# Unmasked attention: each block of value products in two halves of 256 queries, around a unit's max products

**Profile.** The page is one execution under the profiler, slowest core; times in us unless marked ns, Lnnn a source line. Parts: engine busy times, 40 slices in busy tenths (PEclk is TensorE's granted clock), DMA queues, the critical chain, the costliest instruction groups (busy, mean ns, idle before and its releaser), DMA issues. The chain is left out here.

```text
span 2535.6 us, 51754 instructions
## 1 busy us (share of the span) xinstructions
PE 1932.6 (76%) x15116; PEld 1017.1 (40%) x15116; DVE 1636.3 (65%) x3384; ACT 1273.4 (50%) x2501; POOL 502.6 (20%) x943
## 2 busy tenths in 40 slices
PE   2648888888888857499927579898988986639994
PEld 1402111111111136266615435555555554626662
DVE  5778888888888855644455465656566565664443
ACT  2637777777777742033314345555555544203331
POOL 1400000000000000466514400000000000035661
PEclk9969999999999995699968779999999999759997
DMA  6921111111111100411127811111111110041115
GB/s 181 298 62 45 40 43 40 42 40 42 41 42 41 32 0 1 80 43 42 42 80 232 252 50 56 53 53 55 52 54 53 55 51 10 0 74 40 43 42 148
DMA packets 158600, 168.09 MB, mean 66 GB/s; under 512 B 21759, under 2 KB 132095, under 8 KB 158510
## 3 DMA queue, kind: packets, MB, share of 16 engines
q1 hardware_dynamic: 149805, 148.96, 20.9%
q0 software_dynamic: 8704, 17.98, 2.8%
HBM read 89.38 MB, written 75.91 MB: 65 GB/s over the span
## 5 line engine op out<-in xcount | busy, mean ns | idle before, releaser
L898 DVE TENSOR_REDUCE Aa_neg_max<-Aa_p_max 128x2 f32<-128x1024 f32 x512 | 608.4, 1222 | 89.4 <-PE Aa_p_max L993 89.2
L966 ACT ACTIVATE Aa_probs<-Aa_p_sc 128x512 f32<-128x512 f32 x1024 | 558.8, 603 | 159.3 <-PE Aa_p_sc L1004 159.2
L623 ACT ACTIVATE Ba_probs<-Ba_p_sc 128x256 f32<-128x256 f32 (+3 forms) x512 | 217.6, 440 | 130.1 <-PE Ba_p_sc L687 116.6
L1016 PE MATMUL Aa_p_ctx<-Aa_probs,Aa_vs 128*9 128x512 f32 x2048 | 268.6, 596 | 11.3 <-ACT Aa_ctx_sb L957 11.1
L1004 PE MATMUL Aa_p_sc<-Aa_qs,Aa_ks 51*128 51x512 bf16 x1024 | 199.0, 385 | 102.3 <-ACT Aa_probs L966 102.3
L993 PE MATMUL Aa_p_max<-Aa_ks,Aa_qs 48*128 48x512 bf16 x1024 | 201.5, 391 | 61.1 <-DVE Aa_neg_max L898 34.2
L541 DVE TENSOR_REDUCE Ba_neg_max<-Ba_p_max 128x1 f32<-128x128 f32 (+3 forms) x512 | 217.7, 484 | 40.0 <-PE Ba_p_max L660 39.9
L535 DVE TENSOR_REDUCE Ba_neg_max<-Ba_p_max 110x3 f32<-110x399 f32 (+1 forms) x256 | 128.7, 503 | 175.3 <-PE Ba_p_max L651 175.3
L659 PE MATMUL Ba_p_max<-Ba_ks,Ba_qs 108*128 108x128 bf16 (+3 forms) x512 | 139.3, 312 | 58.8 <-DVE Ba_neg_max L541 33.1
L993 PEld LDWEIGHTS Aa_p_max<-Aa_ks,Aa_qs 48*128 48x128 bf16 x1024 | 49.8, 94 | 324.2 <-issue 142.3
L617 ACT ACTIVATE Ba_probs<-Ba_p_sc 110x512 f32<-110x512 f32 (+1 forms) x160 | 95.3, 597 | 160.8 <-PE Ba_p_sc L679 129.8
(11 more groups left out here) (356 smaller groups left out, 3708.2 us busy)
## 6 DMA issues: line engine op xcount, KB each, us to landing
Aa_ks<-k_rows SPq DMA_DIRECT2D x128, 96.0 KB
v_strips<-Bp_strips SPq DMA_DIRECT2D x16, 616.0 KB, 5.4
k_rows<-Bp_parts SPq DMA_DIRECT2D x16, 436.5 KB, 3.6
Ba_ks<-k_rows SPq DMA_DIRECT2D x32, 218.2 KB
q_rows<-Ap_parts SPq DMA_DIRECT2D x16, 384.0 KB, 2.6
k_rows<-Ap_parts SPq DMA_DIRECT2D x16, 384.0 KB, 2.7
Aa_qs<-q_rows SPq DMA_DIRECT2D x128, 48.0 KB
q_rows<-Bp_parts SPq DMA_DIRECT2D x16, 384.0 KB, 2.7
```

What stands on the lines that cost most here:

```text
L623: act.activation(probs[:, prob(v, s), first:SEQ], p_sc[:, bank(v, s), first:SEQ], ACT.Exp)\
L898: dve.tensor_reduce(neg_max[:, v, :, m // TPB, m % TPB], p_max[:, slot(c, m + (m >= TURN))], AX.X, ALU.max, negate=True).then_inc(max_done, 1)
L966: act.activation(probs[:, e % NP, :], p_sc[:, bank(c, e), :], ACT.Exp).then_inc(exps, 1)
L1016: last = pe.matmul(p_ctx[VW * j:VW * j + VC, :], vs[v][:, kt, j, :], probs[:, exp_place(kt, j) % NP, :], start=(kt == 0), stop=(kt == TPB ...
```

**Old kernel.**

| | before |
|---|---|
| median of 3 runs | 2537.64 us |
| profiled execution | 2537.36 us, span 2535.6 us |
| PE busy over the span | 1932.6 us, 76% |
| DVE busy | 1636.3 us, 65% |
| ACT busy | 1273.4 us, 50% |
| from 300 to 700 us, in the unmasked attention: PE / DVE / ACT busy | 325.45 / 346.80 / 314.66 us of 400 |
| granted TensorE clock in that stretch | 1.00 |

**Computes.**

```python
q, k, v = jnp.split(qkv, 3, axis=-1)        # each (B=16, h=16, T=512, dh=8) after the reshape
scores = jnp.einsum('bhqd,bhkd->bhqk', q, k) * SCALE
scores = scores - jnp.max(scores, axis=-1, keepdims=True)
attn = jnp.exp(scores)
attn = attn / jnp.maximum(jnp.sum(attn, axis=-1, keepdims=True), 1e-12)
ctx = jnp.einsum('bhqk,bhkd->bhqd', attn, v)
```

**Patch.** Each block of value products is made as two halves of 256 queries. The first half stands where the block stood, in front of the unit's max products; the second half stands behind them. Only the first half waits, and only the second counts the block as done. The accumulation is opened by the first half of the first block alone.

```diff
-            def value_products(k, c, kt, m=0):
+            def value_products(k, c, kt, half, m=0):
                 n, v, use = at(k, c, m)
-                if kt == 0:
-                    pe.wait_ge(v_loaded[v], 16 * (use + 1))
-                pe.wait_ge(exps, EXPS * n + HG * (kt + 1))
-                if kt == 0:
-                    wait(pe, ctx_copied, n)
+                if half == 0:
+                    if kt == 0:
+                        pe.wait_ge(v_loaded[v], 16 * (use + 1))
+                    pe.wait_ge(exps, EXPS * n + HG * (kt + 1))
+                    if kt == 0:
+                        wait(pe, ctx_copied, n)
+                queries = slice(half * SEQ // 2, (half + 1) * SEQ // 2)
                 for j in range(HG):
-                    last = pe.matmul(p_ctx[VW * j:VW * j + VC, :], vs[v][:, kt, j, :],
-                                     probs[:, exp_place(kt, j) % NP, :], start=(kt == 0), stop=(kt == TPB - 1))
-                last.then_inc(products, 1)
+                    last = pe.matmul(p_ctx[VW * j:VW * j + VC, queries], vs[v][:, kt, j, :],
+                                     probs[:, exp_place(kt, j) % NP, queries], start=(kt == 0 and half == 0),
+                                     stop=(kt == TPB - 1), skip_group_check=True)
+                if half == 1:
+                    last.then_inc(products, 1)
...
+            def halves(k, c, s, half):
+                if s == 1 and inside(k, c, -1):
+                    value_products(k, c, TPB - 1, half, -1)
+                if s in (3, 5, 7) and inside(k, c, 0):
+                    value_products(k, c, (s - 3) // 2, half)
+
             def step(k, c):
                 for s in range(MAXU):
                     if s == TURN:
                         turn(k, c)
                     if inside(k, c, 0):
                         score_unit(k, c, s)
-                    if s == 1 and inside(k, c, -1):
-                        value_products(k, c, TPB - 1, -1)
-                    if s in (3, 5, 7) and inside(k, c, 0):
-                        value_products(k, c, (s - 3) // 2)
+                    halves(k, c, s, 0)
                     if inside(k, c, 2):
                         max_unit(k, c, s)
+                    halves(k, c, s, 1)
```

**Predicted.** The prediction took the ring of waits between TensorE and ScalarE to set the pace. Added switching and cutting costs, 64 x (3 x 0.20 + 0.10) = 45 us, gave 2583 us, range 2560 to 2604 us.

**After the run.** New time over old: 1.0206, so slower.

| | before | after |
|---|---|---|
| median | 2536.86 us (4 runs) | 2590.96 us (4 runs, 2590.4 to 2592.65) |
| ratio to before, 95% interval | | 1.0206 [1.0191, 1.0221] |
| span of the profiled execution | 2535.6 us | 2589.2 us |
| first to last start of a value product | 169.3 to 905.8, 736.5 us | 169.1 to 957.6, 788.5 us |
| one step of 8 units, from one unit 3 to the next | 11.60 us | 12.40 us |

The change makes the kernel 54.1 us slower, and 52.0 us of it lie between the first and the last value product of the unmasked attention. The span grew by 53.6 us, so 1.6 us of that lie outside the stretch.

The account below looks back on a forecast made before the run.

Parts of the forecast that it names:

- The ring: Unmasked attention: waits between TensorE and ScalarE set the pace, 2.68 us per two units; the second half stays in it.
- The price of a cut: Each block's way between score products: fixed 0.10 us paid by each half, plus dearer turn; 1.52 becomes 1.72 us.
- The block in front of the transposes: One of four blocks per group: counted half, 0.10 us, as a switch of operand shape was paid there already.
- VectorE's wait should nearly vanish: VectorE's wait of about 0.34 us for max products nearly goes, as these move ahead of half the value products.
- The strongest way to the other side: If VectorE's late max products set the pace, 256 waits go, 87 us, giving 2451 us; chance of faster 0.06.
- the mis-sized terms: Added time per group in the unmasked attention: 3 x 0.20 + 0.10 us, over 64 groups 45 us.
- The granted clock: TensorE's granted clock should stay as it is.

**Why the prediction was right, and where a step of it was wrong.**

**The main cause.** The kernel is 54.1 us slower because each block of value products has two more changes between the value products and another kind of product, some 0.11 us each, on a ring of waits between TensorE and ScalarE that sets the pace. One block's stretch, from the score product before it to the one after it, went from 1.52 to 1.75 us; four blocks and 64 steps make 51.2 us (three blocks with 0.22 to 0.23 us, and one in front of the transposes with 0.12 us, since there the max products were followed by transposes already, at 0.32 us, and only one such change is new).

**The ring (right).** The prediction said that the score product, its exponential, the next score product, the value products and the max products follow each other without slack, 2.68 us for two units, and that VectorE only follows. With the same halves, but the second one behind the next unit's score product, where TensorE had been waiting for ScalarE, the kernel took 2460.2 us, 79.1 us less than before; the 16 buffers of exponentials that this needs gave nothing alone (ratio 1.0006, 95% interval 0.9993 to 1.002). So work that leaves the ring shortens the kernel, although TensorE has as many matmuls and changes to make. The prediction called the score products behind a block "odd"; they are those of the even units 0, 2, 4 and 6, which changes none of its numbers.

**The price of a cut (nearly the right sum, wrong reason).** The prediction took about 0.10 us of a block's 0.98 us as a fixed part that each half pays, and a further 0.10 us for going from the max products to value products instead of to a score product: 0.20 us. Measured were 0.23 us. But a cut costs nothing: with both halves side by side in front of the max products the block still took 0.98 to 0.99 us and the kernel 2543.19 us, ratio 1.0011 (1.0 to 1.0022). A move costs nothing in itself either: with the whole block behind the max products two of the four blocks' stretches kept 1.51 and 1.57 us, and the 13.9 us by which that kernel was slower come from a third, whose max products waited for a copy of ScalarE. Only both together add two changes of kind. The prediction's sum came close because in this kernel each half is also followed by another kind of product, which is where its fixed 0.10 us belongs. With the cut at 384 queries instead of 256 the kernel took 2590.17 us, so the price hangs on the number of changes and not on how much stands on either side.

The profile shows what goes on at a change. Between a score product and the max products behind it (start 511.60 and 511.83 us in the kernel after) the weights of the second are loaded at 511.61 us, 0.22 us ahead of their use. At each change to or from the value products the weight load and the matmul start together (513.08, 513.63 and 513.64, 513.96 us), and a load takes about 0.09 us. The Trainium skill, "TensorE: Matmul & The Clock Gate", section "Step-by-step: what each phase is for", says that a weight load is pulled ahead of running matmuls where the row groups don't conflict or the load goes to the background weight buffer. The trace agrees in that loads are pulled ahead between score and max products (0.22 us); why none is across a change to or from the value products, it doesn't show. That the open load is the 0.11 us, and not something else that TensorE waits for at a change, was read from such rows and not tried by itself.

What makes a change is the way the matmuls lie on the array, as far as the rows show. Score and max products are two matmuls side by side on 48 or 51 rows each, value products four on 128 rows in strips of columns, the transposes one on 128 rows and 128 columns. The number type doesn't decide: from bf16 max products to a bf16 transpose it is 0.32 us and not 0.22 us, and from the bf16 transpose to the fp32 ones it is 0.07 us for 128 columns. The rows of the array alone don't either: from 256 columns of value products to a transpose it is 0.55 us, as to a score product.

**The block in front of the transposes (right).** The prediction counted half the price there, 0.10 us, as the max products were followed by transposes and so by a change already, and 0.12 us were measured (2.60 for 2.48 us).

**"VectorE's wait should nearly vanish" (wrong).** VectorE's wait for max products grew, from 89.4 to 139.3 us in the whole stage, though the max products came 0.42 us earlier in their unit (0.88 and not 1.30 us after the score product). An engine that follows has idle time equal to the period less its work; the period grew, the work did not. With reductions over half of the keys VectorE worked 254.8 us less, and the stretch from the first to the last value product stayed at 788.5 us. The strongest way to the other side, 87 us faster if VectorE set the pace, falls with the same run, as with the kernel's own outcome. The Trainium skill, "Perfetto Trace Analysis", section "Identifying the Most-Contended Engine", says to optimise first the engine of highest occupancy, which for VectorE is its busy time; before the change that was 346.80 of 400 us in this stage, more than TensorE's 325.45 us, though the page judges TensorE by other measures than matmul busy time. Here the measurement decides otherwise: in the changed kernel (324.86 us of VectorE, 325.81 us of TensorE) taking 42% of VectorE's reduction work away left the steady part as it was, and a new place for half of each block, with VectorE's work unchanged, gave 79.1 us.

**The sizes.** Forecast were 45 us more, 2583 us with a range from 2560 to 2604 us; measured 2590.96 us. Of the 9 us between the 45 us and the measured 54.1 us, about 6 us are the mis-sized terms (0.80 for 0.70 us in a step, 64 steps). Some 1.6 us more of the span lie outside the value products' stretch and are not explained. The granted clock, forecast to stay, was 1.00 from 300 to 700 us in both kernels.

**What to carry to other kernels.**

When engines feed each other in a fixed order, follow the ring from one start to the next of its kind, and ask of a moved piece whether it leaves the ring; bringing the input of a following engine forward only turns into more waiting there. Cutting a group of matmuls in two may be free, but each change between matmuls that lie differently on the array is paid when the pieces add one, so put the pieces where TensorE waits for someone, not between two links of the ring. Before you move a block behind something that waits, look for waits that the block has been covering.

**What was not expected of the hardware.**

- Matmuls of 256 columns, four column strips side by side, cost per column what those of 512 do: 16 of them take 0.98 to 0.99 us from the first to the max products, where 8 took 0.98 us.
- A change between these fp32 matmuls on 128 rows and bf16 matmuls on 48 or 51 rows costs about 0.11 us each way, whatever the length: 0.32 us from the max products to the value products, 0.22 us from the max to a score product. From value products to transposes, both on 128 rows, it costs the same (0.55 us for 256 columns), and from a bf16 to an fp32 transpose there is no such cost (0.07 us for 128 columns). Pieces of 128, 256 and 384 columns take 0.34, 0.55 and 0.77 us to the next kind, which is 0.11 to 0.12 us over 0.22 us for each 128 columns.
- A block of value products had been covering the wait of unit 5's max products for a copy of ScalarE. With the block behind the max products that wait came into the open, and the stretch took 2.04 us for 1.52 us.
